# Last layer of a four-layer graph network: one tile of the totals through TensorE, one low part earlier, one product on VectorE

### What is the reference?

```python
def _L3_gnn_ref(x, S, W, U):
    S = S + jnp.eye(n, dtype=S.dtype)
    h = x @ W
    scores = h @ U @ h.T
    mask = S > 0
    scores = jnp.where(mask, scores, -jnp.inf)
    att = jax.nn.softmax(scores, axis=-1)
    att = att * mask.astype(att.dtype)
    S_tilde = S * att
    return S_tilde @ h

h = jnp.maximum(_layernorm(x, axis=-1), 0.0)
x = x + _L3_gnn_ref(h, adj, L3_gnn_W, L3_gnn_U)
```

### What does the change do?

Tile 21 (last of the middle group, 74 rows) is no longer added to the totals by a transfer; `add_up(1)` takes it straight from its slot with four more ones products. The low part of tile 12 is made at the head of step 26 on VectorE, ahead of the step's mask, minimum and shift. The product of tile 32 (the very last) moves from GpSimd to VectorE, and its low part reads that product directly, without ScalarE's copy into PSUM.

```diff
-OWN_W = [2 * NB - 1] + [n for n in range(2 * NB, NT) if n % 3 != 2]
+OWN_W = [2 * NB - 1] + [n for n in range(2 * NB, NT) if n % 3 != 2] + [NT - 1]
...
-                if gi == 1 and j > 1:
+                if gi == 1 and 1 < j < 10:
                     pool.wait_ge(pf[1], n + 1)
                     pool.wait_ge(tot_copy, 32)
                     wait(pool, tot_dma[j % 2], 16 * summed_by_dma(j))
...
                 act.activation(ring(p_lo, n), full3(n), ACT.Copy).then_inc(phi, 1)
+                if n == NT - 1:
+                    return
                 act.wait_ge(plo, NT + n)
...
                 dve.wait_ge(phi, NT + n + 1)
-                dve.wait_ge(w_copied, n + 1)
                 wait(dve, agg[1], n - 2)
-                dve.tensor_tensor(ring(w_lo, n), ps[0:rows(n % NB), COPY_BANK, 0:CW[n // NB]], f(ring(p_lo, n)),
+                weights = full3(n)
+                if n < NT - 1:
+                    dve.wait_ge(w_copied, n + 1)
+                    weights = ps[0:rows(n % NB), COPY_BANK, 0:CW[n // NB]]
+                dve.tensor_tensor(ring(w_lo, n), weights, f(ring(p_lo, n)),
                                   ALU.subtract).then_inc(plo, 1)
...
-                if s == 25:
-                    weights3_lo(NB)
+                if s in (25, 26):
+                    weights3_lo(s - 25 + NB)
...
                 for n in tiles_at(s, 2):
-                    if n not in (0, NB):
+                    if n not in (0, NB, NB + 1):
                         weights3_lo(n)
...
                     for p in range(2):
-                        pe.wait_ge(tot_dma[p], 16 * (summed_by_dma(10 - p) + 1))
+                        pe.wait_ge(tot_dma[p], 64)
+                    pe.wait_ge(pf[1], 2 * NB)
...
                         for p in range(2):
-                            ins = pe.matmul(at, total(p)[:, k * P:k * P + rows(b)], ones[:, 0:1], start=(p == 0), stop=(p == 1))
+                            pe.matmul(at, total(p)[:, k * P:k * P + rows(b)], ones[:, 0:1], start=(p == 0), stop=False)
+                        ins = pe.matmul(at, slot3(2 * NB - 1)[:, k * P:k * P + rows(b)], ones[0:LAST, 0:1], start=False, stop=True)
```

### Where does the old version spend its time?

How to read it: one execution, slowest core, us unless ns; L and a number is a source line. 1 busy time by engine, 2 the same in 40 slices (tenths; PEclk the granted TensorE clock), 3 DMA queues, 4 the chain that set the end, 5 groups by cost and what they waited for, 6 DMA issues and landing times.

```text
span 384.5 us, 7566 instructions
## 1 busy us (share of the span) xinstructions
PE 374.9 (98%) x2556; PEld 345.6 (90%) x2556; DVE 339.4 (88%) x774; ACT 247.9 (64%) x516; POOL 125.7 (33%) x139
## 2 busy tenths in 40 slices
PE   7999999999999999999999999999999999989994
PEld 6888889999999999999999998898888898989894
DVE  5899899999987698999899779989987999799993
ACT  2544599989778566787779697214442466358872
POOL 1282021101210052333133110026100399449773
PEclk9999999999999999999999999999999999999999
DMA  7996034344100000100000000000000000037611
GB/s 242 370 382 216 0 79 81 59 74 74 22 3 0 2 2 15 43 1 2 3 0 2 0 3 0 2 1 2 0 2 0 3 0 3 0 123 125 100 56 35
DMA packets 13325, 20.40 MB, mean 53 GB/s; under 512 B 1024, under 2 KB 7572, under 8 KB 13288
## 3 DMA queue, kind: packets, MB, share of 16 engines
q1 hardware_dynamic: 10024, 13.49, 10.3%
q0 software_dynamic: 2720, 5.92, 8.6%
q10 hardware_dynamic: 544, 0.52, 0.4%
HBM read 12.10 MB, written 1.39 MB: 35 GB/s over the span
## 4 chain that ended last, share of the span: by engine, by line
PE 92%; DVE 3%; issue 2%; DMA 1%; ACT 1%; DVEq 0%; POOL 0%; POOLq 0%
PE ps L1725 12%; PE ps L1730 11%; PE ps L1726 11%; PE ps L369 10%; PE ps L370 10%; PE ps L371 10%; PE ps L1643 4%; PE ps L1955 3%; PE ps L1956 3%; PE ps L2020 3%; PE ps L2012 3%; PE ps L2014 3%; PE ps L1604 2%; PE ps L1749 1%; DMA wa_hi<-s_sb 1%
## 5 line engine op out<-in xcount | busy, mean ns | idle before, releaser
L1725 PE MATMUL ps<-v_hi,p_hi 128*128 128x258 f32 (+3 forms) x242 | 64.2, 296 | 0.2 <-DVE x_sb L1063 0.2
L1726 PE MATMUL ps<-v_lo,p_hi 128*128 128x258 f32 (+3 forms) x242 | 61.0, 282 | 0.0
L1725 PEld LDWEIGHTS ps<-v_hi,p_hi 128*128 128x128 f32 (+3 forms) x242 | 44.6, 184 | 2.1 <-issue 0.8
L1726 PEld LDWEIGHTS ps<-v_lo,p_hi 128*128 128x128 f32 (+3 forms) x242 | 44.7, 185 | 0.6
L448 POOL TENSOR_TENSOR mr_all<-mr_all,mhalf 128x4 f32<-128x4 f32 (+1 forms) x12 | 13.3, 1111 | 84.5 <-DVE mr_all L958 84.5
L1730 PE MATMUL ps<-v_hi,p_lo 128*128 128x258 f32 (+3 forms) x242 | 40.0, 283 | 0.0
L1045 DVE TENSOR_TENSOR s_sb<-s_sb,ps 128x512 f32<-128x512 f32 (+3 forms) x63 | 38.5, 612 | 0.8 <-PE ps L1712 0.7
L505 POOL TENSOR_TENSOR mid_lo<-adjT_sb,mid_hi 128x512 fp32r<-128x512 f32 (+2 forms) x16 | 22.5, 1405 | 49.8 <-ACT mid_hi L755 49.8
L1730 PEld LDWEIGHTS ps<-v_hi,p_lo 128*128 128x128 f32 (+3 forms) x242 | 32.5, 185 | 0.4 <-DVE p_lo L1247 0.4
L1725 PE MATMUL ps<-big_hi,mid_hi 128*128 128x258 f32 (+3 forms) x121 | 31.7, 294 | 0.0
L2012 PE MATMUL ps<-big_hi,p_lo 128*128 128x256 f32 (+3 forms) x121 | 30.9, 287 | 0.0
(11 more groups left out here) (278 smaller groups left out, 1201.3 us busy)
## 6 DMA issues: line engine op xcount, KB each, us to landing
adjT_sb<-in_adjT_dram SPq DMA_DIRECT2D x1, 2816.0 KB, 16.5
adjT_sb<-in_adjT_dram SPq DMA_DIRECT2D x3, 768.0 KB, 9.2
adjT_sb<-in_adjT_dram SPq DMA_DIRECT2D x1, 1815.0 KB, 21.6
counts<-nz POOLq DMA_DIRECT2D x5, 338.5 KB, 3.6
counts<-nz_more POOLq DMA_DIRECT2D x5, 338.5 KB, 3.7
out_dram<-x_sb SPq DMA_DIRECT2D x10, 128.0 KB
wa_lo<-s_sb POOLq DMA_DIRECT2D x3, 256.0 KB, 4.1
x_sb<-in_x_dram SPq DMA_DIRECT2D x2, 256.0 KB, 3.2
```

Of the source, the lines that this page charges most:

```text
L1725: pe.matmul(out_ap, left_[0][0:k, n % RING, mine], right_[0][0:k, j, 0:cols_], start=(j == 0), stop=False)
L1726: pe.matmul(out_ap, left_[0][0:k, n % RING, mine], right_[1][0:k, j, 0:cols_], start=False, stop=False)
```

### How long did it take before?

| what | value |
| --- | --- |
| time, median of 3 (lowest to highest) | 386.21 us (385.82 to 386.54) |
| time of the profiled execution | 386.35 us |
| its span in the profile | 384.5 us |
| granted TensorE clock, mean | 0.998 |
| busy: TensorE products, VectorE, ScalarE, GpSimd | 98%, 88%, 64%, 33% |

### What happened to the run time?

Run time stayed within half a per cent, up by 0.22%.

The changed kernel took 387.05 us (median of 22 executions, 386.39 to 388.6) against 386.20 us (median of 22, 385.82 to 386.62): ratio 1.0022, 95% interval 1.0015 to 1.0028. It is slower by 0.85 us. Its profiled execution took 387.51 us, with a span of 385.4 us and a mean granted TensorE clock of 0.991.

What follows compares the result with a forecast made beforehand. In the last layer VectorE and TensorE were taken to bound each other. Totals +0.4, last product -0.2 and nothing for the low part made +0.2 us on 386.21: 386.4 us, range 385.5 to 387.0.

Steps and rivals of the forecast that it cites:

- nothing for the first part: Tile 12's earlier low part: TensorE's 1.01 us wait moves to tile 13; gain 0 to 0.3 us, most likely nothing.
- the 0.18 us that "comes back" at the end: Last tile's high-part products on TensorE: start 0.36 us after the previous line's instead of 0.54, without GpSimd's backlog.
- The totals term, +0.4: Middle group's totals: four more ones products cost some 0.9 us, less a 0.49 us wait; +0.4 us net.
- the wait of 0.49 us: TensorE's idle before the first ones product; it goes as the previous transfer should land about 0.99 us sooner: -0.49 us.
- pass on: After the middle group's reciprocal VectorE worked nearly without a gap, so its delay carries through: +0.4 us net.

### Why was the prediction wrong: one part counted as free, one as a gain, and both cost time?

The forecast was 386.4 us and no change that can be told; it became 387.05 us, 0.85 us more than the kernel before, and the slowdown is clear of the measurement's noise. The forecast's sum had three terms: +0.4 us for the totals (four more ones products ahead of the middle group's reciprocal, less a wait for the last transfer), nothing for the earlier low part of tile 12, and -0.2 us for the last product on VectorE.

**Main cause: each of the three parts costs 0.2 to 0.3 us, and the gain at the end did not come.** Put alone into the kernel before, the totals part cost 0.32 us in executions at full clock (mean granted clock 0.996 or more) and 0.22 us in those with a fall of the clock, the earlier low part 0.20 and 0.19 us, the last product 0.22 and 0.28 us. The sums, 0.74 and 0.69 us, come near the 0.79 and 0.81 us by which the whole change was behind in the session that timed it beside the kernel before (over all sessions it is 0.52 us at full clock and 0.79 us with a fall). With only the totals part undone in the changed kernel, the other two still cost 0.53 and 0.32 us, 0.41 us in the median, where the forecast had -0.2 for the two together. So the terms that failed are "nothing for the first part" and the 0.18 us that "comes back" at the end. Each of these differences is known to some 0.05 to 0.15 us (its standard error, estimated from the spread of the executions), and by the medians alone the intervals of the low part and of the last product include no change.

**The last product: the wait was seen rightly, but it moved.** The forecast was that VectorE forms this product without GpSimd's backlog, so that TensorE's last high-part products follow 0.36 us behind the previous ones instead of 0.54. That the backlog made this wait is borne out: without GpSimd's late additions to the last group's totals the kernel before had 0.36 us there (377.32 behind 376.96). What the forecast left out is that GpSimd adds while VectorE multiplies. In six traces with these additions and the last product on VectorE it took 0.80 us in two and 1.09 to 1.11 us in four, where it takes 0.49 with no addition beside it. The low part of tile 31 comes behind it on VectorE, and in the four traces TensorE waited for that instead: it started tile 31's low-part products 0.31 to 0.38 us behind the work ahead of them instead of 0.12. So in the changed kernel's profiled execution 0.08 us was gained at the last tile (0.46 instead of 0.54) and 0.22 us lost at the one before (0.34 instead of 0.12).

**The earlier low part was put at no gain, with up to 0.3 us possible; it is a small loss.** The mechanism was the forecast one: the shift that the low part overtakes comes later, and with it the exponential and tile 13's high part (0.52 us later), so TensorE's idle time of 1.01 us became one of 0.79 us a tile later. But VectorE waited as well (0.27 us, for tile 13's copy), and the later work of TensorE lies some 0.2 us further back: tile 22's low-part products started 26.45 to 26.57 us after the first reciprocal of this layer in the seven traces with the new order, and 26.29 to 26.41 us in the four with the old one.

**The totals term, +0.4, came out about right, in part by luck.** Four more products do take 0.9 us: with the late additions left out of both kernels, the stretch from tile 22's low-part products to the reciprocal took 3.13 us with twelve products and 2.23 us with eight and no wait. But the wait of 0.49 us that the forecast took off was that of one execution. In five traces in which the transfer of tile 21 exists, TensorE waited 0.49, 0.40, about 0.2, 0 and 0 us, as GpSimd issued that transfer anywhere from 360.59 to 361.23 us, and the stretch took 2.22 to 2.99 us; so the part puts the reciprocal back by 0.14 us in one execution and by 0.91 us in another. Nor does such a delay simply "pass on". Where VectorE came to the reciprocal 0.90 us earlier, it lost 0.46 us of that at once, in a product that took 1.19 us beside GpSimd's addition instead of 0.73, and in the kernel before it still had idle times of 0.57 and 1.06 us ahead of the last two low parts. What came through to the end, with this part alone, was 0.27 us in the median (386.61 against 386.34 us).

**The single parts don't add up in every order.** Near the end VectorE and GpSimd take turns, and a shift of less than 0.2 us decides who is held up. With the four products left out of the changed kernel, VectorE reached the middle group's reciprocal 0.88 us earlier, at 366.52 us, then lost time in three products of 1.04 to 1.11 us, and came to the last reciprocal at 379.45 us; the changed kernel without GpSimd's late additions came there at 379.31 us, though it started from 367.43 us. That can be why leaving the four products out gained nothing at full clock (386.61 us, against 386.56 us with them); it is read from one trace and not tested. What share of the loss each part has stays open to some 0.2 us.

**The clock was not foreseen; it is the smaller part of the loss.** Over all executions the changed kernel's mean is 0.72 us above that of the kernel before, and 0.52 us of this stands between the executions at full clock (386.56 and 386.04 us). The remaining 0.2 us is that falls were somewhat more frequent (23 of 33 executions against 47 of 84) and dearer (386.56 to 387.25 us, against 386.04 to 386.46 us). Without the four products no execution of 11 had a mean clock under 0.995, and the median fell by 0.66 us, from 387.24 to 386.58 us; but with the totals part alone falls were no more frequent than before. What brings the clock down stays open.

### What carries over to other kernels?

Time each part of a change alone, at least when its parts have terms of opposite sign: here the term with the minus failed, and its neighbour, put at nothing, with it. A wait of a few tenths of a microsecond, seen in one profiled execution, is a sample: before paying 0.9 us of certain work to remove it, look whether it is there in other executions or in traces of sister kernels. A tiny product is not free where it stands between an engine and what waits for it: twenty-four instructions of one column kept TensorE busy for 2.6 us. And before work is moved onto VectorE, look at what GpSimd does at that moment: in these traces a product of VectorE and an addition of GpSimd on SBUF excluded each other, and the later one paid.

### What did the runs show of the hardware?

The granted TensorE clock fell to its lower level for about 3 us, some 1 us after the ones products, in both profiled executions of the changed kernel, with TensorE busy without a gap before the fall; with the totals part alone it fell while the ones products ran, at 366.4 us. It did so in only some executions of the same program. Eight products of 240 columns in place of the four added ones products of one column left no execution below a mean clock of 0.995 (11 executions, 386.61 to 386.97 us), and so did leaving the four out with nothing in their place (11 executions), so the width of the products is not shown to be the reason.

An elementwise operation of VectorE on two SBUF tiles of 330 columns took 0.72 to 1.19 us instead of 0.49 when a GpSimd addition was running as it started, the longer the more of that addition was still to come: started 0.53 us behind an addition of 0.9 us it took 0.72 us, 0.07 us behind one it took 1.19 us. In all 22 such cases of the eleven traces it ended 0.35 to 0.37 us after the addition's end. GpSimd's addition took 1.25 us instead of 0.90 when VectorE was first by 0.01 us.
